# Graph layers on one core: a gather stop taken out, and strip edges searched in two parts of 16 words

## What was changed

A batch's list of candidate bits is searched in parts of `sublist` words. Strips had one part of 32 words with four rounds of maxima; now they have two of 16 with two rounds, and a small correction finds the slot of an edge in the second part. Lists of other batches are searched as before. GpSimd no longer stops ahead of the eighth gather of batches 3 to 9; the stops of batches 1 and 2 and those ahead of the thirteenth gather stay.

```diff
-def flat(unit):
-    return unit[2] == 1 and unit[3] == 8 * unit[4]
+def sublist(unit):
+
+    if unit[2] > 1:
+        return 16
+    return 8 if unit[3] == 8 * unit[4] else unit[3]
...
-        return u[4] - 1 if flat(u) else 0
+        return u[3] // sublist(u) - 1
...
-                        if b == 7 and 2 < k < NBT - 1:
-
-                            pool.wait_ge(off_done, k + 2)
-                        if b == 7 and k == NBT - 1:
-
-                            pool.wait_ge(lines_done, k - 2)
                         if b == 12 and 2 < k < NBT - 1:
 
                             pool.wait_ge(sel_done, k + 2)
...
-                for q in range(K // 8):
-                    for u in range(nu):
-                        c0, c1 = (u * K * BITS, (u + 1) * K * BITS) if not steps else ((u * K + 8 * q) * BITS, (u * K + 8 * q + 8) * BITS)
-                        n = mark(V.max(Xk[:, u, 8 * q:8 * q + 8], cnd[:, c0:c1]))
-                    if q < K // 8 - 1 and not steps:
-                        for u in range(nu):
+                M = sublist(batch[0])
+                lists = [(u, m) for u in range(nu) for m in range(0, K, M)]
+                for q in range(0, M, 8):
+                    for u, m in lists:
+                        n = mark(V.max(Xk[:, u, m + q:m + q + 8], cnd[:, (u * K + m) * BITS:(u * K + m + M) * BITS]))
+                    if q + 8 < M:
+                        for i, (u, m) in enumerate(lists):
                             yield
-                            need(n - nu + 1 + u)
-                            m = mark(V.match_replace(cnd[:, u * K * BITS:(u + 1) * K * BITS], Xk[:, u, 8 * q:8 * q + 8],
-                                                     cnd[:, u * K * BITS:(u + 1) * K * BITS], 0.0))
+                            need(n - len(lists) + 1 + i)
+                            c = slice((u * K + m) * BITS, (u * K + m + M) * BITS)
+                            r = mark(V.match_replace(cnd[:, c], Xk[:, u, m + q:m + q + 8], cnd[:, c], 0.0))
...
                 if steps:
-                    cg = part[:, 0:nu * GR].rearrange("p (u g) -> p u g", u=nu)
-                    yield from apart(V.tensor_reduce(cg, vk.rearrange("p u (g m) -> p u g m", m=8), AX, ALU.add))
-                    mark(V.tensor_scalar(Xk[:, :, K + 3], cg[:, :, 0], -1.0, 8.0, ALU.mult, ALU.add))
+                    cg = part[:, 0:nu * (steps + 1)].rearrange("p (u g) -> p u g", u=nu)
+                    yield from apart(V.tensor_reduce(cg, vk.rearrange("p u (g m) -> p u g m", m=M), AX, ALU.add))
+                    mark(V.tensor_scalar(Xk[:, :, K + 3], cg[:, :, 0], -1.0, float(M), ALU.mult, ALU.add))
                     V.tensor_reduce(Xk[:, :, K + 1], cg, AX, ALU.add).then_inc(x_ready, 1)
...
-                    yield from apart(V.scalar_tensor_tensor(out=place[:, 0:S], in0=place[:, 0:S], scalar=8.0, in1=place[:, 0:S],
+                    yield from apart(V.scalar_tensor_tensor(out=place[:, 0:S], in0=place[:, 0:S], scalar=float(sublist(batch[0])), in1=place[:, 0:S],
```

More of the change, by code:

```diff
@@ L1242, in extract @@
                 Xk = X[:, k % 2, 0:nu * plan.wide(k)].rearrange("p (u w) -> p u w", u=nu)
-                for q in range(K // 8):
-                    for u in range(nu):
-                        c0, c1 = (u * K * BITS, (u + 1) * K * BITS) if not steps else ((u * K + 8 * q) * BITS, (u * K + 8 * q + 8) * BITS)
-                        n = mark(V.max(Xk[:, u, 8 * q:8 * q + 8], cnd[:, c0:c1]))
-                    if q < K // 8 - 1 and not steps:
-                        for u in range(nu):
+                M = sublist(batch[0])
[5 more added lines that the diff above has]
+                        for i, (u, m) in enumerate(lists):
                             yield
-                            need(n - nu + 1 + u)
-                            m = mark(V.match_replace(cnd[:, u * K * BITS:(u + 1) * K * BITS], Xk[:, u, 8 * q:8 * q + 8],
-                                                     cnd[:, u * K * BITS:(u + 1) * K * BITS], 0.0))
+                            need(n - len(lists) + 1 + i)
+                            c = slice((u * K + m) * BITS, (u * K + m + M) * BITS)
+                            r = mark(V.match_replace(cnd[:, c], Xk[:, u, m + q:m + q + 8], cnd[:, c], 0.0))
                         yield
-                        need(m)
+                        need(r)
                 yield
```

## What the kernel has to compute

```python
def _L0_gnn_ref(h, adj, W, a):            # 4 heads of 32
    Wh = (h @ W).reshape(N, H, D)
    s_src = jnp.einsum('nhd,hd->nh', Wh, a_src)
    s_dst = jnp.einsum('nhd,hd->nh', Wh, a_dst)
    e = s_src[:, None, :] + s_dst[None, :, :]
    e = jnp.where(e >= 0, e, ALPHA * e)
    e = jnp.where(adj[:, :, None] > 0, e, NEG_INF)
    attention = jax.nn.softmax(e, axis=1)
    return jax.nn.elu(jnp.einsum('ijh,jhd->ihd', attention, Wh).reshape(N, H * D))
...
# _L1_gnn_ref: the maximum of x over each node's neighbours, 0 without any
h = jnp.maximum(_layernorm(x, axis=-1), 0.0)
x = x + _L0_gnn_ref(h, adj, L0_gnn_W, L0_gnn_a)
h = jnp.maximum(_layernorm(x, axis=-1), 0.0)
x = x + _L1_gnn_ref(h, adj)
```

## Baseline

| | |
|---|---|
| median of 3 runs | 537.82 us (536.55 to 543.12) |
| the profiled execution | 536.75 us, span 535.2 us |
| VectorE (DVE) busy | 322.2 us, 60% of the span |
| GpSimd (POOL) busy | 326.0 us, 61% |
| TensorE (PE) busy | 303.8 us, 57% |
| gathers from `wh_table` (L744) | 146, 147.3 us |
| gathers from `h_table` (L1640) | 146, 138.0 us |
| DMA share of 36 to 46 us, of 46 to 64 us | 0.02, 0.95 |

### Its profile

The page is one execution under the profiler, slowest core; times in us unless marked ns, Lnnn a source line. Parts: engine busy times, 40 slices in busy tenths (PEclk is TensorE's granted clock), DMA queues, the critical chain, the costliest instruction groups (busy, mean ns, idle before and its releaser), DMA issues. The chain is left out here.

```text
span 535.2 us, 6642 instructions
## 1 busy us (share of the span) xinstructions
PE 303.8 (57%) x2017; PEld 220.0 (41%) x2017; DVE 322.2 (60%) x1225; ACT 141.6 (26%) x330; POOL 326.0 (61%) x360
## 2 busy tenths in 40 slices
PE   0928374956769686859165404164464563636554
PEld 0814141535436353536164403153363462525443
DVE  7985985786666785686556825054363451534554
ACT  1742132141433627361632510010011010100111
POOL 7954444715766665767676147575675757657650
PEclk9978597689787887978686955785775756757758
DMA  7964999796989999982474022111221212212221
GB/s 280 418 268 175 378 400 342 287 320 216 352 297 361 400 404 372 399 311 52 119 273 152 29 73 51 44 47 41 54 58 43 68 51 58 61 49 74 60 58 43
DMA packets 28731, 100.86 MB, mean 188 GB/s; under 512 B 6869, under 2 KB 13397, under 8 KB 20501
## 3 DMA queue, kind: packets, MB, share of 16 engines
q1 hardware_dynamic: 16245, 76.33, 36.7%
q0 software_dynamic: 9344, 19.75, 15.1%
q10 hardware_dynamic: 3104, 4.33, 2.2%
HBM read 93.92 MB, written 6.46 MB: 188 GB/s over the span
## 5 line engine op out<-in xcount | busy, mean ns | idle before, releaser
L744 POOL DMA_INDIRECT G<-wh_table,idx x146 | 147.3, 1009 | 102.4 <-DVE idx L1370 42.5
L1640 POOL DMA_INDIRECT G<-h_table,idx x146 | 138.0, 946 | 76.4 <-issue 41.4
L930 PE MATMUL psf<-adjf,packw 128*128 128x512 f16 x256 | 78.8, 458 | 21.7 <-ACT psf L752 16.4
L1685 PE MATMUL psf<-Sb,OL 128*128 128x128 f32 x292 | 56.8, 347 | 53.1 <-issue 29.5
L1734 DVE TENSOR_TENSOR_SCAN S<-adjf,S,psf 128x512 f32<-128x512 bf16 (+2 forms) x38 | 45.9, 1207 | 59.2 <-remote 29.4
L1685 PEld LDWEIGHTS psf<-Sb,OL 128*128 128x128 f32 x292 | 50.1, 253 | 58.6 <-issue 33.6
L1650 ACT COPY Sb<-psf 128x512 f32<-128x512 f32 (+2 forms) x39 | 21.8, 558 | 195.7 <-remote 126.6
L930 PEld LDWEIGHTS psf<-adjf,packw 128*128 128x128 f16 x256 | 26.6, 112 | 61.3 <-issue 20.0
L1085 PE MATMUL psf<-G,OQ 128*128 128x132 f32 x292 | 45.0, 304 | 8.6 <-issue 5.4
L1673 PE MATMUL psf<-identf,S 128*128 128x128 f32 x146 | 31.4, 351 | 27.5 <-DVE S L1734 20.4
L1665 PE MATMUL psf<-identf,G 128*128 128x128 f32 x146 | 31.1, 348 | 27.8 <-DMA G<-h_table,idx 27.2
(11 more groups left out here) (188 smaller groups left out, 484.4 us busy)
## 6 DMA issues: line engine op xcount, KB each, us to landing
adjf<-in_adj_dram SPq DMA_DIRECT2D x64, 1024.0 KB
adjf<-keep_table SPq DMA_DIRECT2D x4, 960.0 KB
G<-wh_table,idx POOLq DMA_INDIRECT x146
G<-h_table,idx POOLq DMA_INDIRECT x146
out_dram<-rows_out SPq DMA_DIRECT2D x32, 64.0 KB
wh_table<-OQ ACTq DMA_DIRECT2D x7, 272.0 KB, 8.5
h_table<-h1b ACTq DMA_DIRECT2D x3, 384.0 KB
xsf<-in_x_dram SPq DMA_DIRECT2D x2, 512.0 KB, 9.9
```

What stands on the lines that cost most here:

```text
L744: pool.indirect_dma_start(G[:, plan.at[k] + b, :], None, wh_table, bass.IndirectOffsetOnAxis(ap=idx[:, n:n + 1], axis=0)).then_inc(gathere ...
L930: nc.tensor.matmul(o, packw[:, k, :], bits, start=(k == 0), stop=False)
L1640: pool.indirect_dma_start(G1[:, g % NG, q, :], None, h1_table, bass.IndirectOffsetOnAxis(ap=idx[:, n0 + q:n0 + q + 1], axis=0)).then_inc(f ...
L1685: last = nc.tensor.matmul(ps[:, 5 + i % 2, 0:P], OL[:, g % 3, q, :], Sb[:, g % 3, q * P:(q + 1) * P], start=(m in FIRSTB), stop=(m in LASTB))
```

## Expected

VectorE was taken to set the pace at the start, a loop of VectorE, GpSimd and DMA later. 537.8 - 7.2 (search) - 1 (stop) = 529.6 us, about 530; range 524 to 536 us.

## Measured

New time over old: 1.0416, so slower.

The kernel became slower: 564.27 us median (557.49 to 572.74) against 539.81 us of the kernel before in the same runs, a ratio of 1.0416 (95% interval 1.0358 to 1.0473). The forecast was 530 us.

A forecast was written before the change was run, and what follows sets the result against it.

The forecast's parts named there:

- The later stop grows by the same; the last gathers begin as before.: Stop ahead of eighth gather removed: next five gathers 1.8 us earlier, later stop 1.8 us longer, last three or six unmoved.
- VectorE's waits for gathered rows and packed words: Up to 330 us VectorE waits 18.4 us for gathered rows, only 4.9 us for packed words.
- The 0 to 3 us from a quicker landing of the gathers: Last batch, where the stop holds nothing: gathers land quicker behind a shorter queue, 0 to 3 us saved, 1 us likeliest.
- The search in two parts: 7.2 us less: Two strip batches on VectorE: search 10.4 to 5.8 us, plus 1.0 us small operations; 3.6 us less each, nearly all kept.
- The way to slower that was named: Freed gathers collide with VectorE's search; half of thirty stretch from 0.94 to 2.19 us, 19 us more, 549 us.
- Slower by over 2%: Outcome for the whole kernel's time, given a chance of 0.03.

## Review

### Why the prediction was wrong

**The main cause.** In batches 3 to 8 GpSimd used to stop after seven gathers. Without that stop it issues twelve gathers in an unbroken train, and while such a train runs, TensorE's results are seen late by the other engines. In batch 3 the scalar engine's copy of TensorE's sums, which waits for nothing else, started 11.7 us after the matmuls instead of 6.2 us, and VectorE, which needs the copy, stood still with it. VectorE's waits for these sums and for TensorE's offsets grew from 13.7 + 2.5 = 16.2 us to 24.2 + 22.3 = 46.5 us, 30.3 us more, and the second part of the kernel began 27.3 us later. Taking the stops out of the kernel before, with nothing else changed, made it slower by a ratio of 1.0614 (576.61 against 545.16 us). Filling the stop's place in the changed kernel with 2.7 us of GpSimd work that waits for no other engine brought the time back to that of the kernel before (545.64 against 545.16 us), though not to the 541.47 us of the new search with the old stops.

The Trainium skill (Perfetto Trace Analysis, Tensor Engine Instruction (MATMUL, LD_WEIGHTS)) says that TensorE's end in a profile is estimated, and that its semaphore update goes out only when PSUM has acknowledged the writes. The trace agrees in so far as the end of the matmuls of batch 3 in the profile, 123.53 us, is not the moment at which another engine acts on the result, 135.22 us.

**"The later stop grows by the same; the last gathers begin as before."** This is the step that failed: the prediction let the five gathers behind the removed stop begin 1.8 us earlier and the stop ahead of the thirteenth gather, which stays, hold 1.8 us longer. It took the removed stop as 1.8 us that GpSimd loses, and the moment at which the later stop lets go, when TensorE's `select` is done, as given. But that moment hangs on the gathers: `select` needs VectorE's work on TensorE's offsets, and the offsets were themselves seen late during the train. The train of batch 4 in the changed kernel shows it, with TensorE's packing (L927, L928) and its offsets for batch 5 (L981), then VectorE's first operation on these offsets (L1297):

```profile
154.32 1.97 PE L927 MATMUL psf<-adjf,packw 128*128 128x512 f16 x8
156.22 0.39 PE L928 MATMUL psf<-cnum,ones_b 1*128 1x512 f16 x1
156.54 0.38 PE L981 MATMUL psf<-X,tri 128*128 128x3 f32 x2
```

```profile
165.74 0.16 DVE L1297 SCALAR_TENSOR_TENSOR mid<-psf,per_n 128x3 f32<-128x3 f32 x1 [5.63 <-remote]
```

The offsets were over by 156.92 us and VectorE took them up 8.8 us later, 2.4 us after the train's last gather had ended (163.30 us). The later stop grew from 1.40 to 9.94 us in batch 3, and to 7.7 us on average over six batches. A hint stood in the profile before, where TensorE's offsets for batch 4 came while the gathers of batch 3 ran:

```profile
128.32 0.39 PE L984 MATMUL psf<-X,tri 128*128 128x3 f32 x2
```

They were over by 128.71 us, and the stop that waited only for them let go at 132.13 us. The forecast counted this wait as time lost and did not ask why it lasted 3.4 us beyond the work. It also went by VectorE's waits for gathered rows and packed words alone; the 13.7 us that VectorE already waited for TensorE's sums were left out.

**The 0 to 3 us from a quicker landing of the gathers.** Nothing of it can be seen in the time. VectorE's waits for gathered rows went from 23.8 us (18.4 us, and 5.4 us for which the profile names no releaser) to 21.6 us, against 30.3 us more in its waits for TensorE.

**The search in two parts: 7.2 us less.** The size of the operations was right, the gain at the end was not: with the new search alone, the stops left in, the kernel took 541.47 us against 545.16 us, ratio 0.9928, about 4 us. In batch 1 of the changed kernel the search took 5.4 us (52.01 to 57.41 us), where 5.8 us were reckoned and the kernel before had taken 10.4 us. In batch 0 it was as short, but what followed it ran into other work. VectorE, kernel after, then GpSimd in the same kernel, then VectorE of the kernel before:

```profile
30.54 1.30 DVE L1256 TENSOR_SCALAR valid<-X 128x128 f32<-128x128 f32 x1
31.87 1.25 DVE L1257 COPY X<-rown 128x4 f32<-128x4 f32 x1
...
33.34 1.12 DVE L1261 TENSOR_SCALAR X<-part 128x4 f32<-128x4 f32 x1
```

```profile
26.44 8.00 POOL L710 TENSOR_TENSOR G<-G,OQ 128x512 f32<-128x512 f32 x6
```

```profile
35.22 0.23 DVE L1258 TENSOR_SCALAR valid<-X 128x128 f32<-128x128 f32 x1
```

Three small operations of VectorE that now come while GpSimd adds rows, until 34.44 us, take 1.30, 1.25 and 1.12 us; before, the first of them came after the adds and took 0.23 us. So batch 0 gave its indices only 0.7 us earlier. After batch 1 the lead was 3.65 us, and the gathers of batch 3 began 3.45 us earlier, which is about what the kernel gained with the new search alone. The Trainium skill (SBUF — State Buffer, SBUF: two separate sides) says that VectorE in a 2-port mode and GpSimd take a shared port pair for a whole instruction and block each other. The stretch from 0.23 to 1.30 us agrees, though the profile does not show the mode of an operation.

**The way to slower that was named** was a collision of gathers with VectorE's search, with half of thirty gathers stretched from 0.94 to 2.19 us. It isn't what happened: the gathers' mean went from 1009 to 1021 ns only, and VectorE's busy time fell from 322.2 to 316.9 us. Slower by over 2% got a chance of 0.03, and the way that came true was not among the rivals.

**What stays open.** Why TensorE's results are seen late during a train of gathers isn't shown, nor whether the results or only their signals are late, as the ends of matmuls in a profile are estimated. Bytes are not the reason: in the single run with rows of 32 instead of 544 bytes the copy in batch 3 still came 11.6 us after the matmuls. A full set of DMA engines isn't either: in batch 3 their share was 0.19 to 0.29 from 128 to 132 us, in the middle of the delay. Trains with fewer rows in a gather weren't tried. How long a gap must be is only bounded: with 2.7 us of other work in it no later stop of the six batches waited over 2.20 us. With 0.6 us three of the six still waited 6 to 9 us, and the kernel took 553.21 us against 540.88 us; of the other three, one (batch 6) had waited only 2.07 us without any gap.

### What to carry to other kernels

A wait that looks like lost time on an engine off the critical path can be the gap in which another engine's results get through, as here, where taking it out turned 545.16 us into 576.61 us. Before it is taken out, look whether those who wait for TensorE start long after its last matmul, and at what moment they are let go. Here a gap behind the seventh gather, where TensorE's results were due, was enough; other places for it were not tried. A gain in one serial stretch is also worth only what the next operation can take up: here 5.0 us less search in batch 0 (10.4 to 5.4 us), against about 1 us of new small operations, became 0.7 us, because it ended inside GpSimd's adds.

### What was not expected of the hardware

- In trains of gathers TensorE's results are seen late, in batch 3 by 6.2 us with seven gathers in the train and by 11.7 us with twelve. In batch 3 the copy of TensorE's sums began 1.6 us (kernel before) and 2.3 us (changed kernel) after the end of the train's last gather, 2.6 us with rows of 32 bytes, and 0.3 us with the stops alone taken out of the kernel before. It isn't total: in batch 4 of the changed kernel a copy came 4.8 us late (153.59 to 158.40 us) in the middle of a train.
- TensorE itself can be slowed: in batch 3 of the changed kernel its weight loads for packing start about 0.71 us apart (124.53, 125.25, 125.95 us), with the train running. Why isn't shown; in the train of batch 4 eight packing matmuls took 1.97 us, as in batch 3 of the kernel before.
- From the scalar engine to VectorE a signal takes 0.03 us in the same batch, so not every engine's signals are late.
